# FFN loop: the quantised hidden block transposed by one DMA per row block instead of on TensorE

## Chip, cores and metric

The kernel runs on one core of a Trainium2 chip. The metric is the device time of one execution in microseconds. Engine names: TensorE (PE), VectorE (DVE), ScalarE (ACT), GpSimd (POOL) and SyncE (SP), which here only issues DMAs.

## What is computed

Two transformer-like layers over x of shape (8, 256, 512): gated cross-attention (an mLSTM form), a gated FFN with quantised activations and ternary weights, a second gated cross-attention, and a gated bit-sliced linear layer. The change lies in the FFN stage (D_FF is 2048):

```python
def rmsnorm(x):
    return x * jax.lax.rsqrt(jnp.mean(x * x, axis=-1, keepdims=True) + 1e-06)
def activation_quant(x):
    scale = 127.0 / jnp.clip(jnp.max(jnp.abs(x), axis=-1, keepdims=True), 1e-05, None)
    return jnp.clip(jnp.round(x * scale), -128, 127) / scale
def bitlinear(x, w):      # weight_quant: w to -1, 0, 1 times mean(|w|)
    return jnp.einsum('bsi,oi->bso', activation_quant(rmsnorm(x)), weight_quant(w))
# the FFN: h = silu(bitlinear(x, w1)) * bitlinear(x, w2); out = bitlinear(h, w3)
x = x + jnp.tanh(g_ffn[0]) * FFN(_layernorm(x, axis=-1), w1, w2, w3)
```

## The kernel before

The program has four phases, one per layer half. `phase2` is the FFN. It works through NT = 16 row blocks of 128 rows; x (all blocks) stays in SBUF, and the weights w1, w2 (up) and w3 (down) are there in bf16, transposed. Phase 2 runs from about 346 us to 604 us of the span.

For one row block n:
- `statistics` and `scale` (VectorE) and `norm` (GpSimd) normalise x two blocks ahead, `y_round` (ScalarE) quantises it, `x_turn` (TensorE) transposes it into a PSUM bank, `x_evac` (ScalarE) casts it to bf16.
- Four times (k = 0 to 3, 512 columns each): `up` (TensorE, L1507 and L1511) makes two products into PSUM, `silu` (ScalarE, L1414), `product` (VectorE, L1191, and the maximum of |h|, L1193), `square` with its sum (ScalarE, L1419).
- One block later: `h_sums` (VectorE, L1200), `h_norm` (GpSimd, L1330 to L1336), `h_scale` (VectorE, L1207 to L1210) give the scale `c3`; `h_round` (ScalarE, L1425, four times) multiplies h by it and adds the constant ROUND, which leaves integers of at most 127 in the low bits of an f32.
- `h_turn` (TensorE, L1519) transposes h in 16 pieces of 128x128 into two PSUM banks, `h_evac` (fills 0 and 2 on ScalarE, L1429; fills 1 and 3 on VectorE, L1215) subtracts ROUND and casts to bf16 in `hT`.
- Two blocks later: `down` (TensorE, L1527, 16 matmuls) and `residual` (VectorE, L1220), then SyncE stores the block of x in DRAM.

The blocks are software-pipelined. In `body(n)` each engine works on block n and on the leftovers of n - 1 and n - 2 in a fixed order written out by hand; engines meet only through semaphores, and each executes its own queue in order. Blocks 0, 1, 14 and 15 are written out, the others are a `Fori` loop of two blocks.

A side job runs through the same loop: for each block SyncE loads two "planes" of the last layer's weights (`load_planes`, 256 KB each), ScalarE takes their tanh (`plane_tanh`, L1434), and GpSimd sums them (`sum_planes`, L1342 to L1350), after `norm` in its order. SyncE also stages the attention weights for phase 3 (Wq in four pieces, Wo in two, 1 MB each) right after it has loaded the FFN weights.

Of the kernel before, what the change touches and what calls it, by code (L numbers as in the profile page):

```python
# [23 lines left out]
P = 128  # L24
# [29 lines left out]
def fence(eng, sem):  # L54

    eng.sem_inc(sem, 1)  # L56
# [8 lines left out]
class Core:  # L65
# [11 lines left out]
    def sb(self, ctx, name, shape, dt):  # L77
        return ctx.enter_context(self.nc.sbuf_tensor(name, shape, dt))
# [977 lines left out]
def phase2(core):  # L1056
# [3 lines left out]
    with ExitStack() as ph:  # L1060
# [3 lines left out]
        def w_up(g, k):  # L1064
# [14 lines left out]
        sil = sb("f_sil", [P, 2, SL])  # L1079
        junk = sb("f_junk", [P, 2, SL])  # L1080
        h = sb("f_h", [P, 2, FF])
        hT = sb("f_hT", [P, FC, P], BF16)
        hmax, hss = sb("f_hmax", [P, 2, NSL]), sb("f_hss", [P, 2, NSL])
# [8 lines left out]

        psA, psB, ring, psO, psX = core.bank[0:4:2], core.bank[1:4:2], core.bank[4:6], core.bank[6], core.bank[7]
        names = ("chain h_chain hmax fence pool_chain pool_h_chain pool_fence mv xc r2 cq sab y x_tr x_ev a_mm b_mm sil h sq "
                 "hs rb c3 yh h_tr ev_act ev_dve o_mm res stored staged plane_in0 plane_in1 plane_th plane_sub plane_chain plane_sum plane_out fence_sp "
                 "tail_sq tail_var tail_ln tail_exp tail w_up1 w_up2 w_up3 w_down vec_in bias_in mask_th small bias_clip bias_sign bias_made bias_out").split()
# [7 lines left out]
        def _(sp):  # L1104
# [7 lines left out]
            def turn_n(n):  # L1112
                sp.wait_ge(s["res"], n + 1)
                fence(sp, s["fence_sp"])
                sp.dma_start(core.x_d[bass.ds(n, 1), :, :].rearrange("a p e -> p (a e)"), x_tile(n)).then_inc(s["stored"], 16)
                sp.wait_ge(s["stored"], 16 * (n + 1))
                fence(sp, s["fence_sp"])

# [12 lines left out]
            for k in range(NSL):  # L1131
                sp.dma_start_transpose(w3T[:, 4 * k:4 * k + 4, :], core.wq_d[2][:, k * SL:(k + 1) * SL]).then_inc(s["w_down"], 16)
            for g in range(NKV):
                sp.dma_start(wq_place(core.pool32)[:, :, g * GD:(g + 1) * GD],
                             t["L1_xattn_Wq"].rearrange("(c p) n -> p c n", p=P)[:, :, g * GD:(g + 1) * GD]).then_inc(s["staged"], 16)
            for g in range(2):
                load_wo(core, sp, g).then_inc(s["staged"], 16)

            def turn_i(i):
                for p in range(2):  # L1140
                    sp.wait_ge(s["plane_sub"], 2 * i + p + 1)
                    fence(sp, s["fence_sp"])
                    load_planes(2 * i + 2 + p, p)
                    turn_n(2 * i + p)

            turn_i(0)
            sp.wait_ge(s["bias_made"], 1)
            sp.dma_start(core.gb_d.rearrange("(p c) -> p c", c=EC), br[:]).then_inc(s["bias_out"], 16)
            with sp.Fori(1, NT // 2 - 1) as i:
                turn_i(i)  # L1150
            turn_n(NT - 2)
            sp.wait_ge(s["plane_sum"], NT)
            sp.dma_start(core.wsum_d, wsum[:]).then_inc(s["plane_out"], 16)
            turn_n(NT - 1)
            sp.wait_ge(s["plane_out"], 16)
            sp.wait_ge(s["bias_out"], 16)
# [3 lines left out]
        def _(dve):  # L1160
# [51 lines left out]

            def h_evac(n, f):
                dve.wait_ge(s["h_tr"], 4 * n + f + 1)
                dve.tensor_scalar(hT[:, 4 * f:4 * f + 4, :], ring[1][:].rearrange("p (c n) -> p c n", c=4), -ROUND, None,  # L1215
                                  ALU.add).then_inc(s["ev_dve"], 1)

# [5 lines left out]
            def body(n, p, down, prev, nxt, norm):  # L1223
                if prev is not None:
                    h_sums(prev, 1 - p)
                if norm is not None:
                    statistics(norm)
                if prev is not None:
                    h_scale(prev, 1 - p)
                if nxt is not None:  # L1230
                    dequantise(nxt, 1 - p)
                product(n, p, 0)
                if down is not None:
                    residual(down, p)
                product(n, p, 1)
                if prev is not None:
                    h_evac(prev, 1)
                if norm is not None:
                    scale(norm)
                product(n, p, 2)  # L1240
                if prev is not None:
                    h_evac(prev, 3)
                product(n, p, 3)
# [41 lines left out]
            last_add()  # L1285
            body(0, 0, None, None, 1, 2)
            body(1, 1, None, 0, 2, 3)
            with dve.Fori(1, NT // 2 - 1) as i:
                body(2 * i, 0, 2 * i - 2, 2 * i - 1, 2 * i + 1, 2 * i + 2)
                body(2 * i + 1, 1, 2 * i - 1, 2 * i, 2 * i + 2, 2 * i + 3)  # L1290
            body(NT - 2, 0, NT - 4, NT - 3, NT - 1, None)
            body(NT - 1, 1, NT - 3, NT - 2, None, None)
            h_sums(NT - 1, 1)
            h_scale(NT - 1, 1)
            residual(NT - 2, 0)
            for f in (1, 3):
                h_evac(NT - 1, f)
            residual(NT - 1, 1)
# [98 lines left out]
        def _(act):  # L1397
# [29 lines left out]
            def h_evac(n, f):  # L1427
                act.wait_ge(s["h_tr"], 4 * n + f + 1)
                act.activation(hT[:, 4 * f:4 * f + 4, :], ring[0][:].rearrange("p (c n) -> p c n", c=4), ACT.Copy,  # L1429
                               bias=-ROUND).then_inc(s["ev_act"], 1)  # L1430

# [4 lines left out]
            def body(n, p, prev, nxt, norm):  # L1436
# [48 lines left out]
            for q in range(NSL):  # L1485
                h_round(NT - 1, 1, q)
            for f in (0, 2):
                h_evac(NT - 1, f)

        @block.tensor  # L1490
        def _(pe):
# [21 lines left out]

            def h_turn(n, p, fills):
                for f in fills:
                    pe.wait_ge(s["yh"], 4 * n + f + 1)
                    pe.wait_ge(s["ev_dve"] if f % 2 else s["ev_act"], 2 * n + f // 2)
                    for c in range(4):
                        mm = pe.transpose(ring[f % 2][:, c * P:(c + 1) * P], h[:, p, (4 * f + c) * P:(4 * f + c + 1) * P], core.ident[:])  # L1519
                    mm.then_inc(s["h_tr"], 1)  # L1520

            def down(n):
                pe.wait_ge(s["res"], n)
                pe.wait_ge(s["ev_act"], 2 * n + 2)
                pe.wait_ge(s["ev_dve"], 2 * n + 2)
                for c in range(FC):
                    mm = pe.matmul(psO[:], hT[:, c, :], w3T[:, c, :], start=(c == 0), stop=(c == FC - 1))  # L1527
                mm.then_inc(s["o_mm"], 1)

            def body(n, p, down_n, prev, nxt):  # L1530
# [12 lines left out]

            x_turn(0)
            body(0, 0, None, None, 1)
            body(1, 1, None, 0, 2)
            pe.wait_ge(s["w_down"], 16 * NSL)
            with pe.Fori(1, NT // 2 - 1) as i:
                body(2 * i, 0, 2 * i - 2, 2 * i - 1, 2 * i + 1)
                body(2 * i + 1, 1, 2 * i - 1, 2 * i, 2 * i + 2)  # L1550
            body(NT - 2, 0, NT - 4, NT - 3, NT - 1)
            body(NT - 1, 1, NT - 3, NT - 2, None)
            down(NT - 2)
            h_turn(NT - 1, 1, range(4))
            down(NT - 1)
# [762 lines left out]
```

## Time and profile before

| | |
|---|---|
| Time, median of 3 runs | 1358.5 us (1355.78 to 1359.34) |
| The profiled execution: its time | 1361.28 us |
| its span in the profile | 1359.6 us |
| TensorE busy / mean granted clock | 90% / 0.974 of 2.4 GHz |
| VectorE, ScalarE, GpSimd busy | 68%, 57%, 45% |
| First and last matmul of phase 2 | 354.5 us, 601.1 us |
| Landing of a 1 MB piece of Wq / Wo | 8.9 us / 10.6 us |

Busy shares are those of the whole span; TensorE's busy time is modelled at its ends, so that 90% isn't 90% of its peak. Times in the rows further down are microseconds from the span's start.

### The profile page before, as it was taken

To read this page: it belongs to the slowest core of one execution; us is meant where nothing else is said; L and a number is where in the kernel's file an instruction comes from. 1 tells how busy PE (TensorE), PEld (TensorE's weight loads), DVE (VectorE), ACT (ScalarE), POOL (GpSimd) and SP (SyncE) were. 2 spreads that over 40 slices of the span, in tenths; PEclk is the share of its full clock that TensorE was granted. 3 is DMA by queue.
4 is the path that set the end of the run, shared out by engine and by line. 5 is a ranking of instruction groups with operands and counts; after the bars stand their busy time and mean duration, and the time that the engine had idled before them with its cause. 6 is when DMAs were issued, how large, how long until landed. Compare 5 with 4: busy or idle time off the path is not lost. (4 is left out here: it accounts for less than half of the span.)

```text
span 1359.6 us, 23426 instructions
## 1 busy us (share of the span) xinstructions
PE 1228.4 (90%) x7370; PEld 968.2 (71%) x7370; DVE 923.7 (68%) x1850; ACT 772.3 (57%) x1800; POOL 618.1 (45%) x636
## 2 busy tenths in 40 slices
PE   3899999999589998956889999999999999999688
PEld 3788888888244454435678888888888888888466
DVE  6578888874567777637667666666665666675375
ACT  3687777764367777746555554554545545455221
POOL 4224788886456566423233343333333333333143
PEclk9899999999699999989999999999999999999989
DMA  6464354432771111120300101010010101000142
GB/s 185 153 223 166 125 168 152 155 132 78 153 258 54 62 46 54 62 91 18 109 24 26 53 1 54 23 54 23 15 51 10 54 23 54 23 16 8 44 144 107
DMA packets 79425, 110.63 MB, mean 81 GB/s; under 512 B 33793, under 2 KB 37889, under 8 KB 79105
## 3 DMA queue, kind: packets, MB, share of 16 engines
q1 hardware_dynamic: 79360, 109.82, 24.9%
q8 instruction: 35, 0.57, 0.2%
q14 instruction: 30, 0.24, 0.1%
HBM read 75.20 MB, written 28.31 MB: 76 GB/s over the span
## 5 line engine op out<-in xcount | busy, mean ns | idle before, releaser
L1905 ACT ACTIVATE pr<-bank,s_nbias,q_scale 128x256 f32<-128x256 f32 x256 | 141.2, 562 | 208.0 <-DVE s_nbias L1738 208.0
L1834 POOL TENSOR_TENSOR pr<-pr,p_rden 128x512 f32<-128x512 f32 x64 | 99.0, 1547 | 193.7 <-DVE p_rden L1742 193.7
L1830 POOL TENSOR_TENSOR q_scale<-q_me,neg_half 128x4 f32<-128x4 f32 x64 | 64.7, 1012 | 121.6 <-DVE q_me L1721 121.6
L1750 DVE TENSOR_TENSOR pT_lo<-bank,pT_hi 128x512 fp32r<-128x512 f32 x128 | 82.3, 685 | 50.9 <-ACT pT_hi L1914 49.1
L1823 POOL TENSOR_TENSOR q_sq<-q_raw 128x512 f32<-128x512 f32 x64 | 67.1, 1049 | 105.7 <-ACT q_raw L1893 105.7
L438 DVE SCALAR_TENSOR_TENSOR D<-bank,D 128x384 f32<-128x384 f32 x128 | 70.2, 553 | 65.7 <-PE bank L961 57.4
L1742 DVE RECIPROCAL p_rden<-p_den 128x4 f32<-128x4 f32 x64 | 11.4, 178 | 152.2 <-ACT pr L1905 152.2
L1966 PE MATMUL bank<-wo_hi,oT_hi 128*128 128x512 f32 x256 | 102.8, 401 | 9.3 <-DVE wo_lo L1687 7.1
L1966 PE MATMUL bank<-wq_hi,a_xT_hi 128*128 128x512 f32 x256 | 106.5, 416 | 1.7 <-DVE a_xT_lo L1706 1.7
L1966 PE MATMUL bank<-wo_hi,oT_lo 128*128 128x512 f32 x256 | 101.8, 398 | 0.0
L1966 PE MATMUL bank<-wo_lo,oT_hi 128*128 128x512 f32 x256 | 101.8, 398 | 0.0
L1966 PE MATMUL bank<-wq_hi,a_xT_lo 128*128 128x512 f32 x256 | 101.6, 397 | 0.0
L1966 PE MATMUL bank<-pool_r,a_xT_hi 128*128 128x512 f32 x256 | 101.2, 396 | 0.0
L887 PE MATMUL bank<-pool_r,cT_hi 128*128 128x512 f32 x256 | 92.7, 425 | 2.3 <-DVE l_abs L395 2.3
L633 POOL TENSOR_SCALAR_AFFINE_SELECT D<-D 128x512 f32<-128x512 f32 x64 | 43.0, 672 | 100.6 <-ACT D L758 100.2
L1893 ACT ACTIVATE q_raw<-bank 128x512 f32<-128x512 f32 x64 | 38.3, 599 | 86.7 <-PE bank L1966 86.7
L1732 DVE TENSOR_REDUCE s_nmax<-bank 128x2 f32<-128x512 f32 x128 | 82.0, 682 | 0.0
L1966 PE MATMUL bank<-k_hi,qT_hi 128*128 128x256 f32 x256 | 77.1, 301 | 1.5 <-DVE qT_lo L1725 1.5
L2011 PE MATMUL bank<-ident,pr 128*128 128x128 f32 x512 | 66.7, 273 | 8.8 <-DVE pr L1744 8.3
L626 POOL TENSOR_SCALAR w_stage_int<-w_stage 128x1024 bf16<-128x1024 f32 x24 | 71.2, 2973 | 6.0 <-DVE w_stage L494 6.0
L2011 PEld LDWEIGHTS bank<-ident,pr 128*128 128x128 f32 x512 | 58.8, 140 | 20.0 <-DVE pr L1744 10.6
L1966 PE MATMUL bank<-k_hi,qT_lo 128*128 128x256 f32 x256 | 72.3, 282 | 0.0
(291 smaller groups left out, 3805.1 us busy)
## 6 DMA issues: line engine op xcount, KB each, us to landing
w_stage<-in_L_ffn_w SPq DMA_DIRECT2D x48, 512.0 KB, 3.9
w_int_scratch<-w_stage_int SPq DMA_DIRECT2D x24, 256.0 KB, 2.3
x_res<-in_x SPq DMA_DIRECT2D x8, 512.0 KB, 6.0
ctx_in<-in_ctx SPq DMA_DIRECT2D x8, 512.0 KB, 5.4
kT_scratch<-kT_out SPq DMA_DIRECT2D x8, 512.0 KB, 3.6
v_scratch<-v_out SPq DMA_DIRECT2D x8, 512.0 KB, 4.8
planes<-in_L_ffn_pweight SPq DMA_DIRECT2D x16, 256.0 KB, 2.8
planes<-in_L_ffn_nweight SPq DMA_DIRECT2D x16, 256.0 KB, 3.0
```

Of the source, the lines that this page charges most:

```text
L438: dve.scalar_tensor_tensor(out=d, in0=psS[i][:, 0:BLK], scalar=DH ** -0.5, in1=d, op0=ALU.mult, op1=ALU.mult).then_inc(s["C_rdy"], 1)
L626: pool.tensor_scalar(w_int[c % 2], w_buf[(NC + c) % 3], -ROUND, None, ALU.add).then_inc(s["w_int"], 1)
L633: pool.affine_select(out=d, in_=d, compare_op=ALU.is_ge, fill=0.0, base=0, pattern=[[0, 4], [1, P]], channel_multiplier=-1).then_inc(s["D_ ...
L887: mm = pe.matmul(out, *passes[k], start=(k == 0), stop=(k == len(passes) - 1))
L1732: last = dve.tensor_reduce(nmax[:, 2 * j:2 * j + 2], psS[j][:].rearrange("p (h t) -> p h t", h=2), AX.X, ALU.max, negate=True)
L1750: dve.tensor_tensor(pT_lo[:, j, :], psP[j][:], pT_hi[:, j, :].bitcast(F32), ALU.subtract).then_inc(s["p_lo"], 1)
L1823: pool.tensor_tensor(q_sq[:], q_raw[:], q_raw[:], ALU.mult).then_inc(s["q_sq"], 1)
L1830: pool.tensor_tensor(q_scale[:, p, :], q_me[:], core.neg_half[:, 0:GH], ALU.pow).then_inc(s["q_rs"], 1)
L1834: pool.tensor_tensor(pr[:, GH // 2:], pr[:, GH // 2:], rden[:, GH // 2:].unsqueeze(2).to_broadcast([P, GH // 2, S]), ALU.mult).then_inc(s[ ...
L1905: last = act.activation(pr[:, h, :], psS[h // 2][:, (h % 2) * S:(h % 2 + 1) * S], ACT.Exp, bias=nbias[:, h:h + 1], scale=q_scale[:, p, h:h ...
L1966: mm = pe.matmul(out, a_, b_, start=(start and k == 0), stop=(stop and k == n - 1))
L2011: mm = pe.transpose(psP[j][:, h * P:(h + 1) * P], pr[:, h, j * P:(j + 1) * P], core.ident[:])
```

## The change

For each row block, h is cast by one VectorE operation from SBUF to SBUF (`h_cast`, ROUND subtracted, into the single buffer `hq`, bf16) and one DMA transpose issued by SyncE writes `hT`, which now has two buffers. `h_turn` and both `h_evac` are gone. `down` moves behind `up` 2 in TensorE's order and `residual` behind product 2 in VectorE's. SyncE's queue is rewritten: per block it waits for `hq`, transposes, loads planes, stores the previous block of x without waiting for the store, and in blocks 2 to 7 issues one piece of the attention weights. All block loops are written out instead of `Fori`. `square` writes its unused output into the `sil` buffer that it follows, instead of into `junk`.

```diff
-        junk = sb("f_junk", [P, 2, SL])
-        hT = sb("f_hT", [P, FC, P], BF16)
+        hq = sb("f_hq", [P, FF], BF16)
+        hT = sb("f_hT", [P, 2, FC, P], BF16)
...
             def turn_n(n):
                 sp.wait_ge(s["res"], n + 1)
-                fence(sp, s["fence_sp"])
                 sp.dma_start(core.x_d[bass.ds(n, 1), :, :].rearrange("a p e -> p (a e)"), x_tile(n)).then_inc(s["stored"], 16)
-                sp.wait_ge(s["stored"], 16 * (n + 1))
-                fence(sp, s["fence_sp"])
...
-            for g in range(NKV):
-                sp.dma_start(wq_place(core.pool32)[:, :, g * GD:(g + 1) * GD],
-                             t["L1_xattn_Wq"].rearrange("(c p) n -> p c n", p=P)[:, :, g * GD:(g + 1) * GD]).then_inc(s["staged"], 16)
-            for g in range(2):
-                load_wo(core, sp, g).then_inc(s["staged"], 16)
...
+            def h_turn(n, p):
+                sp.wait_ge(s["hq"], n + 1)
+                sp.dma_start_transpose(hT[:, p], hq[:]).then_inc(s[f"hT{p}"], 16)
+
+            for n in range(NT):
+                h_turn(n, n % 2)
+                if n + 2 < NT:
+                    sp.wait_ge(s["plane_sub"], n + 1)
+                    load_planes(n + 2, n % 2)
+                if n == 1:
+                    sp.wait_ge(s["bias_made"], 1)
+                    sp.dma_start(core.gb_d.rearrange("(p c) -> p c", c=EC), br[:]).then_inc(s["bias_out"], 16)
+                if n >= 1:
+                    turn_n(n - 1)
+                if 2 <= n < NKV + 4:
+                    stage_weights(n - 2)
...
-            def h_evac(n, f):
-                dve.wait_ge(s["h_tr"], 4 * n + f + 1)
-                dve.tensor_scalar(hT[:, 4 * f:4 * f + 4, :], ring[1][:].rearrange("p (c n) -> p c n", c=4), -ROUND, None,
-                                  ALU.add).then_inc(s["ev_dve"], 1)
+            def h_cast(n, p):
+                dve.wait_ge(s["yh"], NSL * (n + 1))
+                if n >= 1:
+                    dve.wait_ge(s[f"hT{1 - p}"], 16 * ((n - 1) // 2 + 1))
+                dve.tensor_scalar(hq[:], h[:, p, :], -ROUND, None, ALU.add).then_inc(s["hq"], 1)
...
                 product(n, p, 0)
-                if down is not None:
-                    residual(down, p)
                 product(n, p, 1)
                 if prev is not None:
-                    h_evac(prev, 1)
+                    h_cast(prev, 1 - p)
                 if norm is not None:
                     scale(norm)
                 product(n, p, 2)
-                if prev is not None:
-                    h_evac(prev, 3)
+                if down is not None:
+                    residual(down, p)
                 product(n, p, 3)
...
             h_scale(NT - 1, 1)
+            h_cast(NT - 1, 1)
             residual(NT - 2, 0)
-            for f in (1, 3):
-                h_evac(NT - 1, f)
             residual(NT - 1, 1)
...
-                act.activation(junk[:, k % 2, :], h[:, p, k * SL:(k + 1) * SL], ACT.Square,
+                act.activation(sil[:, k % 2, :], h[:, p, k * SL:(k + 1) * SL], ACT.Square,
...
-                if prev is not None:
-                    h_evac(prev, 0)
...
-                if prev is not None:
-                    h_evac(prev, 2)
...
             def down(n):
                 pe.wait_ge(s["res"], n)
-                pe.wait_ge(s["ev_act"], 2 * n + 2)
-                pe.wait_ge(s["ev_dve"], 2 * n + 2)
+                pe.wait_ge(s[f"hT{n % 2}"], 16 * (n // 2 + 1))
...
                 up(n, p, 0)
-                if down_n is not None:
-                    down(down_n)
                 up(n, p, 1)
                 if nxt is not None:
                     x_turn(nxt)
-                if prev is not None:
-                    h_turn(prev, 1 - p, (0, 1))
                 up(n, p, 2)
-                if prev is not None:
-                    h_turn(prev, 1 - p, (2, 3))
+                if down_n is not None:
+                    down(down_n)
                 up(n, p, 3)
```

## Rows read from the trace of the kernel before

**Rows 1.** The page, busy time, share of the span and instructions of each engine.
```profile
PE 1228.4 (90%) x7370; PEld 968.2 (71%) x7370; DVE 923.7 (68%) x1850; ACT 772.3 (57%) x1800; POOL 618.1 (45%) x636
```

**Rows 2.** Timeline of VectorE, ten row blocks apart: start, duration, engine, line, operation [idle before].
```profile
408.05 0.21 DVE L1207 TENSOR_SCALAR f_m<-f_hm,f_rb 128x1 f32<-128x1 f32 x1 [1.00 <-POOL f_rb L1336]
...
549.09 0.21 DVE L1207 TENSOR_SCALAR f_m<-f_hm,f_rb 128x1 f32<-128x1 f32 x1 [0.98 <-POOL f_rb L1336]
```

**Rows 3.** Stretch of one row block: length, busy time (instructions) of each engine, clock, DMA.
```profile
450.37:464.47 14.10, 12.94 (x70) 6.85 (x68) 10.52 (x25) 10.53 (x21) 8.70 (x15) 1.00 0.17 56
```

**Rows 4.** Timeline from product 3 of one block to product 3 of the next.
```profile
460.60 0.69 DVE L1191 TENSOR_TENSOR f_h<-f_sil,bank 128x512 f32<-128x512 f32 x1 [0.50 <-ACT f_sil L1414]
...
460.92 3.62 PE L1527 MATMUL bank<-w3T,f_hT 128*128 128x512 bf16 x16
461.33 0.63 ACT L1419 ACTIVATE f_junk<-f_h 128x512 f32<-128x512 f32 x1 [0.75 <-DVE f_h L1191]
...
465.47 0.68 DVE L1191 TENSOR_TENSOR f_h<-f_sil,bank 128x512 f32<-128x512 f32 x1
...
468.95 0.69 DVE L1191 TENSOR_TENSOR f_h<-f_sil,bank 128x512 f32<-128x512 f32 x1 [1.42 <-ACT f_sil L1414]
...
469.53 1.28 POOL L1342 TENSOR_TENSOR planes<-planes 128x512 f32<-128x512 f32 x1
...
470.27 0.68 DVE L1215 TENSOR_SCALAR f_hT<-bank 128x512 bf16<-128x512 f32 x1
...
470.87 0.68 DVE L1174 TENSOR_REDUCE f_amax<-f_xc 128x1 f32<-128x512 f32 x1
...
472.20 0.69 DVE L1191 TENSOR_TENSOR f_h<-f_sil,bank 128x512 f32<-128x512 f32 x1
...
472.28 0.72 ACT L1402 ACTIVATE f_y<-f_xc,f_cq 128x512 f32<-128x512 f32 x1 [1.22 <-DVE f_cq L1179]
...
473.38 0.62 ACT L1419 ACTIVATE f_junk<-f_h 128x512 f32<-128x512 f32 x1
...
474.70 0.69 DVE L1191 TENSOR_TENSOR f_h<-f_sil,bank 128x512 f32<-128x512 f32 x1 [0.50 <-ACT f_sil L1414]
```

**Rows 5.** Waits from 400 to 585 us: waiter <- releaser, total us, times, longest us.
```profile
DVE f_h L1191 <- ACT f_sil L1414: 24.7, 25, 1.7
...
DVE f_h L1191 <- PE bank L1511: 0.5, 1, 0.5
```

**Rows 6.** Instructions of three VectorE lines: count, shortest/median/longest ns, first and last start.
```profile
L418 DVE TENSOR_SCALAR ms<-M_row x8: 273/1758/1760, 35.2 to 299.7; 16x256 bf16<-16x256 f32 x8
...
L494 DVE TENSOR_SCALAR w_stage<-w_stage x24: 683/690/1134, 133.3 to 306.4; 128x1024 f32<-128x1024 f32 x24
...
L1687 DVE TENSOR_TENSOR wo_lo<-w_stage,wo_hi x4: 2293/2293/2293, 642.8 to 682.0; 128x2048 fp32r<-128x2048 f32 x4
```

**Rows 7.** Timeline of phase 1, GpSimd and VectorE side by side.
```profile
109.07 1.92 POOL L609 TENSOR_TENSOR h_n<-h_raw,h_rsi 128x1024 f32<-128x1024 f32 x1 [0.57 <-DVE h_rsi L472]
109.37 1.76 DVE L418 TENSOR_SCALAR ms<-M_row 16x256 bf16<-16x256 f32 x1
```

**Rows 8.** SyncE's weight transposes (L1130) with their landings, then landings of plane loads (L1109).
```profile
L1130 SPq DMA_TRANSPOSE w1T<-w_int_scratch x6: 1943/2424/3951, 351.9 to 365.2; - x6
...
DMA to landing us min/median/max: 4.6/5.2/6.5
...
DMA to landing us min/median/max: 2.7/2.9/11.3
```

**Rows 9.** Timeline of the end of phase 2.
```profile
590.03 2.56 ACT L1425 ACTIVATE f_h<-f_h,f_c 128x512 f32<-128x512 f32 x4 [2.25 <-DVE f_c L1209]
...
596.03 5.03 PE L1527 MATMUL bank<-w3T,f_hT 128*128 128x512 bf16 x16 [0.88 <-DVE f_hT L1215]
```

**Rows 10.** Block 0: TensorE's wait in the timeline, and the stretch in which its clock fell (columns of rows 3).
```profile
365.98 1.06 PE L1507 MATMUL bank<-w1T,f_xqT 128*128 128x512 bf16 x4 [2.95 <-ACT f_sil L1414]
...
366.00:370.00 4.00, 2.75 (x8) 0.78 (x8) 3.20 (x7) 2.97 (x7) 3.21 (x5) 0.60 1.12 210
```

More of the change, by code:

```diff
@@ L1091, in phase2 @@
         wsum = sb("plane_sum", [P, EC * E])
-        psA, psB, ring, psO, psX = core.bank[0:4:2], core.bank[1:4:2], core.bank[4:6], core.bank[6], core.bank[7]
+        psA, psB, psO, psX = core.bank[0:4:2], core.bank[1:4:2], core.bank[6], core.bank[7]
         names = ("chain h_chain hmax fence pool_chain pool_h_chain pool_fence mv xc r2 cq sab y x_tr x_ev a_mm b_mm sil h sq "
-                 "hs rb c3 yh h_tr ev_act ev_dve o_mm res stored staged plane_in0 plane_in1 plane_th plane_sub plane_chain plane_sum plane_out fence_sp "
+                 "hs rb c3 yh hq hT0 hT1 o_mm res stored staged plane_in0 plane_in1 plane_th plane_sub plane_chain plane_sum plane_out fence_sp "
                  "tail_sq tail_var tail_ln tail_exp tail w_up1 w_up2 w_up3 w_down vec_in bias_in mask_th small bias_clip bias_sign bias_made bias_out").split()
@@ L1132, in _, with stage_weights @@
                 sp.dma_start_transpose(w3T[:, 4 * k:4 * k + 4, :], core.wq_d[2][:, k * SL:(k + 1) * SL]).then_inc(s["w_down"], 16)
-            for g in range(NKV):
-                sp.dma_start(wq_place(core.pool32)[:, :, g * GD:(g + 1) * GD],
-                             t["L1_xattn_Wq"].rearrange("(c p) n -> p c n", p=P)[:, :, g * GD:(g + 1) * GD]).then_inc(s["staged"], 16)
-            for g in range(2):
-                load_wo(core, sp, g).then_inc(s["staged"], 16)
[L1139 to L1151, printed above, removed]
+            def stage_weights(k):
+                if k < NKV:
+                    cols = slice(k * GD, (k + 1) * GD)
+                    sp.dma_start(wq_place(core.pool32)[:, :, cols], t["L1_xattn_Wq"].rearrange("(c p) n -> p c n", p=P)[:, :, cols]
+                                 ).then_inc(s["staged"], 16)
+                else:
+                    load_wo(core, sp, k - NKV).then_inc(s["staged"], 16)
+            def h_turn(n, p):
[13 more added lines that the diff above has]
+                    stage_weights(n - 2)
             sp.wait_ge(s["plane_sum"], NT)
@@ L1154, in _ @@
             turn_n(NT - 1)
+            sp.wait_ge(s["stored"], 16 * NT)
             sp.wait_ge(s["plane_out"], 16)
@@ L1285, in _ @@
             last_add()
[L1286 to L1292, printed above, removed]
+            for n in range(NT):
+                body(n, n % 2, n - 2 if n >= 2 else None, n - 1 if n >= 1 else None, n + 1 if n + 1 < NT else None,
+                     n + 2 if n + 2 < NT else None)
             h_sums(NT - 1, 1)
             h_scale(NT - 1, 1)
+            h_cast(NT - 1, 1)
             residual(NT - 2, 0)
-            for f in (1, 3):
-                h_evac(NT - 1, f)
             residual(NT - 1, 1)
@@ L1425, in h_round @@
                 act.activation(v, v, ACT.Copy, scale=c3[:], bias=ROUND).then_inc(s["yh"], 1)
[L1427 to L1430, printed above, removed]
             def plane_tanh(n, i, p):
@@ L1486, in _ @@
                 h_round(NT - 1, 1, q)
-            for f in (0, 2):
-                h_evac(NT - 1, f)
         @block.tensor
@@ L1512, in up, with body @@
                 mm.then_inc(s["b_mm"], 1)
[L1514 to L1520, printed above, removed]
             def down(n):
                 pe.wait_ge(s["res"], n)
-                pe.wait_ge(s["ev_act"], 2 * n + 2)
-                pe.wait_ge(s["ev_dve"], 2 * n + 2)
+                pe.wait_ge(s[f"hT{n % 2}"], 16 * (n // 2 + 1))
                 for c in range(FC):
-                    mm = pe.matmul(psO[:], hT[:, c, :], w3T[:, c, :], start=(c == 0), stop=(c == FC - 1))
+                    mm = pe.matmul(psO[:], hT[:, n % 2, c, :], w3T[:, c, :], start=(c == 0), stop=(c == FC - 1))
                 mm.then_inc(s["o_mm"], 1)
-            def body(n, p, down_n, prev, nxt):
+            def body(n, p, down_n, nxt):
                 up(n, p, 0)
-                if down_n is not None:
-                    down(down_n)
                 up(n, p, 1)
@@ L1536, in body @@
                     x_turn(nxt)
-                if prev is not None:
-                    h_turn(prev, 1 - p, (0, 1))
                 up(n, p, 2)
-                if prev is not None:
-                    h_turn(prev, 1 - p, (2, 3))
+                if down_n is not None:
+                    down(down_n)
                 up(n, p, 3)
             x_turn(0)
[L1545 to L1552, printed above, removed]
+            for n in range(NT):
+                if n == 2:
+                    pe.wait_ge(s["w_down"], 16 * NSL)
+                body(n, n % 2, n - 2 if n >= 2 else None, n + 1 if n + 1 < NT else None)
             down(NT - 2)
-            h_turn(NT - 1, 1, range(4))
             down(NT - 1)
```

## The prediction

> **What bounds the kernel now.** I read the page first and the row blocks of the FFN loop last. The page says that TensorE is busy for 90% of the span and VectorE for 68% [rows 1]. That invites the reading that anything taken off TensorE comes back as time, so the next view has to be one of the stage itself. The loop over row blocks is perfectly regular: the same instruction starts at 408.05 and, ten blocks later, at 549.09 [rows 2], so a block takes 14.10 us. In one such block TensorE is busy 12.94 us, VectorE 10.52, ScalarE 10.53, GpSimd 8.70 [rows 3]. None is full; something goes round a ring.
>
> The ring is in the timeline of one block [rows 4]. The four products (VectorE, L1191) are its milestones; I call their starts P0 to P3. Block by block:
> - P3 to P0, 460.60 to 465.47, 4.87 us: product, square (ScalarE 461.33), its sum, four small GpSimd operations, three VectorE scalars up to c3, the next block's product 0.
> - P0 to P1, 465.47 to 468.95, 3.48 us: with c3 ScalarE rounds the previous block's h four times (2.56, as in [rows 9]), squares, makes silu 1; product 1 waits 1.42 us for it.
> - P1 to P2, 468.95 to 472.20, 3.25 us: pure VectorE work in order: product 1, its maximum, h_evac 1 (470.27), amax (470.87), three scalars, product 2.
> - P2 to P3, 472.20 to 474.70, 2.50 us: ScalarE work in order: y_round (472.28), h_evac 2, square 2 (473.38), silu 3, and product 3 waits for it.
> The sum is 14.10, the period. TensorE is in none of the four parts. The waits say the same [rows 5]: over the loop product waits 24.7 us for silu and 0.5 for a matmul. TensorE's 90% is a consequence, not the bound.
>
> **The change, part by part.**
>
> *Removed from TensorE:* 16 transposes per block. They are off the ring, so 0 us. TensorE keeps 48 matmuls of 512 columns. Sixteen of them take 3.62 us from the first's start to the last's end [rows 4], 0.22 each, so 48 are 10.4 us, a group of four 0.87, and the x transposes add some 0.5: 11 us of a 14 us period.
>
> *Removed from ScalarE:* h_evac 0 and 2. The first lies in P1 to P2, where VectorE decides: 0. The second lies in P2 to P3 and is on the ring: y_round to square 2 was 1.10. Now square 2 needs only y_round and product 2, which it follows by 0.73 as square 3 follows product 3 (461.33 after 460.60), then 1.32 from square to product 3 (473.38 to 474.70). P2 to P3 becomes 2.05, so **-0.45 us**.
>
> *residual moves* from behind product 0, where VectorE then idles 1.42 us for silu 1 [rows 4], to behind product 2. Product and maximum take 1.32 us of VectorE time (as 468.95 to 470.27), residual 0.66 more: 1.98, just under the 2.05 that ScalarE needs. So it costs nothing, with 0.07 us to spare; its cover is gone if it is longer. In its old place it saves nothing, since P1 waits for ScalarE.
>
> *h_evac 1 and 3 leave VectorE, h_cast comes.* h_evac 3 sat in P2 to P3 and is replaced by the residual. h_evac 1 in P1 to P2 held VectorE for 0.60 us (470.27 to 470.87) and h_cast takes its place, on the ring. Its form, 128x2048 f32 in SBUF to bf16, isn't in this trace. The 16x256 f32 to bf16 of L418 takes 273 ns at its shortest and the 128x1024 f32 of L494 683 [rows 6]: 768 more elements cost 410 ns, 0.53 ns each, so 2048 elements take 683 + 0.53 x 1024 = **1.22 us**. The upper bound is L1687, 2048 elements of a two-input operation, at 2.29 us [rows 6]. I take 1.22, since both rows are of the same operation with one input in SBUF and one of them has the same types. But L418 usually takes 1758 ns: it then starts while a GpSimd operation of 1.92 us runs, and ends 0.14 us after that one's end (109.07 + 1.92 = 110.99; 109.37 + 1.76 = 111.13) [rows 7]. Such an operation is held until the GpSimd instruction under way ends, and then needs its elements' time only. In our block GpSimd runs L1342 from 469.53 to 470.81, i.e. 0.58 to 1.86 us after P1, fixed to the ring by the norm chain, and h_cast is due 1.32 after P1. So it is held to 1.86, streams 2048 x 0.53 = 1.08, ends at 2.94, and amax starts at about 2.86 instead of 1.92: **+0.94 us**. Unheld it would be 1.32 + 1.22 - 0.08 = 2.46: +0.54. GpSimd's next operation starts 1.1 us later; it is busy for 8.70 us of 14.10 [rows 3], and those 5.4 idle us cover that.
>
> *Period:* 14.10 + 0.94 - 0.45 = 14.59. This holds for blocks 1 to 13, which have a cast and a norm: 13 x 0.49 = **+6.4**. Blocks 14 and 15 have no norm, GpSimd is through early and the cast unheld: 2 x (0.54 - 0.45) = **+0.2**.
>
> *The DMA transpose.* Weight transposes of the same size (512x512 bf16, 512 KB) from DRAM take SyncE 2.42 us each and land 5.2 us after issue (4.6 to 6.5), while ten of them are issued in a row [rows 8]. From SBUF none is shown. The bounds are those of the plain 256 KB plane loads, 2.7 at the shortest and 11.3 at the longest [rows 8]. I take 5.2, the same operation and size. What must it fit? h_cast ends 2.94 after P1; the down product that reads hT comes one block later behind up 2. That group's second half needs the product 0 of its own block (0.75 after P0), so TensorE reaches down at P0 + 1.6. That is 14.59 - 3.48 - 2.94 + 1.6 = 9.8 us later, and down may slip 2.9 us more before up 3 delays silu 3. So a landing within 12 us costs nothing. hq is single: the next cast comes 13 us after this one's end, which also holds. On SyncE's queue, plane_sub, res and the weight piece stand behind the hq wait in the order in which they become true anyway; a 1 MB piece is issued after residual, 10 us ahead of the next transpose. The later down: h_cast and down lie in different blocks now, residual stays one block behind as before.
>
> Here a rule of the Trainium skill speaks against the change. Its page "VectorE: DVE Perf Modes", section "The three transpose paths", gives 390 ns for a 128x128 bf16 transpose on TensorE and 1309 ns by the DMA crossbar. By that figure sixteen in series would be an estimated 21 us, far over the slack; by the row they come at 2.42 us for sixteen blocks. By the skill's figure the total would come out about where rival 2 puts it; the sum goes by the row.
>
> *Staging moved, fences and store waits dropped, Fori unrolled:* the 6 MB were issued behind the weight transposes, and nothing waited for them; no instruction starts differ between looped and unrolled blocks. 0 us; a gain isn't excluded, but no row carries one.
>
> *The tail* is where the transpose isn't hidden. Before, the last h_round ends at 592.59 (590.03 + 2.56) and the last down starts at 596.03, 3.44 later [rows 9]. Now cast 1.22, issue 0.1 (as residual to store), landing 5.2, 0.1: 6.6, so +3.2 (+2.6 with a landing of 4.6, +4.5 with 6.5). TensorE idles about 7 us ahead of it. It ran the last down in 5.03 us [rows 9], between the 3.62 of 2.4 GHz and the 16 x 512 / 1.2 GHz = 6.8 of the lower clock. I take 5.8: +0.8. Tail: **+4.0**.
>
> *Sum:* 6.4 + 0.2 + 4.0 = +10.6 on the profiled execution's 1361.3 (its span is 1359.6). That run is 0.2% above the median of 1358.5; the same +10.6 on the median is **1369**, +0.8%.
>
> **Rivals.** "No change" means within 0.3%, 4.1 us, about what a measurement of this kernel can tell.
> 1. *TensorE is the bound after all* (ends faster). For it: 12.94 of 14.10 us busy. If it set the pace, its 11 us of work plus the 1.2 us in which it idles now [rows 3] give a period of 12.2, 13 x -1.9 + 4.2 = -21, 1338. Against: no product waits for a matmul. It decides once a block is shorter by over (4.0 + 4.1) / 13 = 0.6 us. 11%.
> 2. *The transpose from SBUF is slow.* Below 12 us of landing it costs nothing, beyond that the period is the landing plus 1.6 (cast and two handovers). Sixteen blocks taken one after the other at four times the row, 4 x 5.2 = 20.8 us, give 22.4, +8.3 x 13 = +108, 1477. For: its source is SBUF, which no row shows. Against: [rows 8]. 10%.
> 3. *h_cast at one element a cycle*: 2.29, unheld; amax 1.32 + 2.29 - 0.08 = 3.53, +1.61 - 0.45 = +1.16 a block: 15.1, with blocks 14 and 15 and the tail +22, 1381. 8%.
> 4. *The cast isn't held and the tail short*: 13 x 0.09 + 0.2 + 2.6 = +4.0, 1362.5, no change. For: it meets GpSimd in one instruction only. 12%.
> 5. *TensorE's clock falls in the loop.* It fell to 1.2 GHz in block 0, where TensorE had idled 2.95 us for silu [rows 10]; the longest idle I get is 1.7 us (up 2's second half). A fall of some us is covered by 3 us of slack; at 1.2 GHz throughout, 48 matmuls take 20.5 and the period is 22: 1369 to 1466. 6%.
> The forecast keeps 53%.
>
> **Numbers.** The forecast's own range: held partly or wholly (+0.3 to +0.7 a block), tail 3.4 to 6.5: 1366 to 1375. The range 1360 to 1386 adds rivals 3 and 4 and the low end of 5, together about 78%; it leaves out 1 and 2. Faster 0.11 (rival 1), no change 0.12 (rival 4), slower 0.77.
>
> **What would show it.** Right: a period near 14.6 with P1 to P2 at 4.2 and P2 to P3 at 2.05; h_cast about 1.6 us long by the profile and ending 1.1 after L1342; transposes landing in 5 us with no wait at down; about 7 us between the last h_round and down. Wrong: a period under 14 with products waiting for matmuls before (1), a wait for hT at L1527 or at h_cast (2), a cast of 2.3 us (3), clock below full in the loop (5).

## The result and the profile after

After: 1364.97 us, median of 4 runs (1364.19 to 1366.52). Before, run on the same chip: 1357.76 us (1355.78 to 1359.34). The ratio is 1.0055, 95% interval 1.0038 to 1.0073: slower by 7.2 us, where the forecast said 1369 and +10.6. The profiled execution took 1364.19 us, its span is 1362.5.

The page after, its busy times (busy us, share of the span, instructions):

```profile
PE 1204.3 (88%) x7097; PEld 936.8 (69%) x7114; DVE 924.1 (68%) x1834; ACT 757.9 (56%) x1768; POOL 627.7 (46%) x636
```

TensorE is 24 us and ScalarE 14 us less busy than in [rows 1], and the kernel is slower. The stretch of one row block, with the columns of [rows 3]:

```profile
461.38:475.89 14.51, 11.26 (x52) 4.87 (x52) 10.78 (x24) 9.67 (x19) 9.54 (x15) 1.00 0.54 153
```

TensorE has lost 1.68 us of work to [rows 3], and the block is 0.41 us longer. The same block in the timeline, lines of after that answer to [rows 4] (L1196 is the product, L1223 the cast, L1142 SyncE's transpose, L1227 the residual):

```profile
462.38 0.68 DVE L1196 TENSOR_TENSOR f_h<-f_sil,bank 128x512 f32<-128x512 f32 x1
...
465.85 0.69 DVE L1196 TENSOR_TENSOR f_h<-f_sil,bank 128x512 f32<-128x512 f32 x1 [2.07 <-ACT f_sil L1414]
...
466.42 1.27 POOL L1342 TENSOR_TENSOR planes<-planes 128x512 f32<-128x512 f32 x1
...
467.17 1.60 DVE L1223 TENSOR_SCALAR f_hq<-f_h 128x2048 bf16<-128x2048 f32 x1
...
467.77 1.90 POOL L1345 TENSOR_TENSOR planes<-planes,plane_w 128x512 f32<-128x512 f32 x1
...
468.70 0.67 DVE L1179 TENSOR_REDUCE f_amax<-f_xc 128x1 f32<-128x512 f32 x1
...
468.80 1.93 SPq L1142 DMA_TRANSPOSE f_hT<-f_hq  x1
...
469.98 0.68 DVE L1196 TENSOR_TENSOR f_h<-f_sil,bank 128x512 f32<-128x512 f32 x1
...
471.30 0.74 DVE L1227 SCALAR_TENSOR_TENSOR x_res<-bank,f_out_s,x_res 128x512 f32<-128x512 f32 x1
...
472.04 0.69 DVE L1196 TENSOR_TENSOR f_h<-f_sil,bank 128x512 f32<-128x512 f32 x1
...
476.89 0.68 DVE L1196 TENSOR_TENSOR f_h<-f_sil,bank 128x512 f32<-128x512 f32 x1
```

The starts of the five products give the ring:

| us | before | forecast | after |
|---|---|---|---|
| P3 to P0 | 4.87 | 4.87 | 4.85 |
| P0 to P1 | 3.48 | 3.48 | 3.47 |
| P1 to P2 | 3.25 | 4.19 | 4.13 |
| P2 to P3 | 2.50 | 2.05 | 2.06 |
| period | 14.10 | 14.59 | 14.51 |

Products still wait for the silu and hardly for a matmul; the lines answer to [rows 5], 400 to 585 us:

```profile
DVE f_h L1196 <- ACT f_sil L1414: 27.2, 13, 2.3
...
DVE f_h L1196 <- PE bank L1500: 0.7, 1, 0.7
```

All casts and all transposes of after (count: shortest/median/longest ns, first and last start), and the transposes' landings:

```profile
L1223 DVE TENSOR_SCALAR f_hq<-f_h x16: 1216/1596/1610, 377.7 to 593.1; 128x2048 bf16<-128x2048 f32 x16
...
L1142 SPq DMA_TRANSPOSE f_hT<-f_hq x16: 1317/1856/2838, 379.2 to 594.4; - x16
...
DMA to landing us min/median/max: 4.2/4.3/5.2
```

The end of phase 2, lines that answer to [rows 9], with the first work of phase 3, which was at 605.18 before:

```profile
589.86 0.21 DVE L1212 TENSOR_SCALAR f_m<-f_hm,f_rb 128x1 f32<-128x1 f32 x1 [2.24 <-POOL f_rb L1336]
...
590.55 2.56 ACT L1425 ACTIVATE f_h<-f_h,f_c 128x512 f32<-128x512 f32 x4 [2.25 <-DVE f_c L1214]
...
593.14 1.23 DVE L1223 TENSOR_SCALAR f_hq<-f_h 128x2048 bf16<-128x2048 f32 x1 [2.44 <-ACT f_h L1425]
...
598.81 1.61 PE L1507 MATMUL bank<-w3T,f_hT 128*128 128x512 bf16 x4 [5.11 <-DMA f_hT<-f_hq]
...
604.14 0.75 DVE L1227 SCALAR_TENSOR_TENSOR x_res<-bank,f_out_s,x_res 128x512 f32<-128x512 f32 x1 [9.11 <-PE bank L1507]
...
607.99 1.91 ACT L1843 ACTIVATE wq_hi<-pool 128x2048 fp32r<-128x2048 f32 x1 [14.88 <-PEq L99]
```

From the last h_round's end to the last down there are 5.70 us (598.81 - 593.11), 3.44 before.

The two spans differ by 2.9 us only, since the profiled execution of before reached the first product of the FFN at 366.05 and that of after at 360.25, with the same code ahead of it; the other profiled executions below reach it between 360.0 and 361.8. So I compare by stage. Behind the FFN the two are alike, 754.4 us (1359.6 - 605.18) and 754.5 (1362.5 - 607.99). From that first product to phase 3 it is 239.1 us before (605.18 - 366.05) and 247.7 after (607.99 - 360.25): +8.6, inside the interval of the ratio (+5 to +10 us). By the scale c of each block (L1207 before, L1212 after) it divides thus: thirteen periods with a cast and a norm, 377.83 to 563.25 before and 371.86 to 563.33 after, **+6.05**; the two without a norm, **+0.44**; from the last c to phase 3, 15.84 and 18.13, **+2.3**; block 0, -0.2. The +0.44 isn't the change's own price: in after one of these two blocks takes 13.62 us at a granted clock of 0.87, and its product 3 waits for a matmul, while in experiment 4, with the same order of work, it takes 12.92 at full clock (before had 13.05).

```profile
563.33:576.95 13.62, 11.96 (x48) 5.02 (x48) 8.33 (x19) 9.17 (x18) 4.68 (x9) 0.87 0.39 96
...
573.01 0.69 DVE L1196 TENSOR_TENSOR f_h<-f_sil,bank 128x512 f32<-128x512 f32 x1 [0.70 <-PE bank L1500]
```

```profile
564.65:577.57 12.92, 11.35 (x61) 6.08 (x61) 8.33 (x19) 9.06 (x18) 4.69 (x9) 1.00 0.39 90
```

### The profile page after: what moved, and what is told of

Same layout as the page of the kernel before. It is cut to its first block and busy times, and to the rows that moved or that the text cites. A ratio compares the mean times of both kernels' runs of the same rounds, so it can differ in the third digit from the quotient of the medians.

```text
span 1362.5 us, 22354 instructions
## 1 busy us (share of the span) xinstructions
PE 1204.3 (88%) x7097; PEld 936.8 (69%) x7114; DVE 924.1 (68%) x1834; ACT 757.9 (56%) x1768; POOL 627.7 (46%) x636
## 5 line engine op out<-in xcount | busy, mean ns | idle before, releaser
L1500 PE MATMUL bank<-w1T,f_xqT 128*128 128x512 bf16 x189 | 53.1, 404 | 25.0 <-DVE f_h L1196 24.9
L1982 PEld LDWEIGHTS bank<-ident,pr 128*128 128x128 f32 x512 | 58.8, 140 | 20.3 <-DVE pr L1715 10.6
```

The costliest lines, as they stand in the source:

```text
L1500: mm = pe.matmul(psB[k % 2][:], xqT[:, p, c, :], w_up(1, k)[:, c, :], start=(c == 0), stop=(c == EC - 1))
L1982: mm = pe.transpose(psP[j][:, h * P:(h + 1) * P], pr[:, h, j * P:(j + 1) * P], core.ident[:])
```

## Experiments

All edits are to after unless said otherwise, and each ratio is against runs of before on the same chip. The chips differ a little (the medians of before lie between 1355.4 and 1357.8 us), so versions are compared by their ratios and by stretches of their profiles. After's ratio is 1.0055 (1.0038 to 1.0073).

**1. The cast one product earlier.** In P0 to P1 VectorE idles 2.07 us for the silu; behind product 1 the cast lies on the ring.

```diff
                 product(n, p, 0)
-                product(n, p, 1)
                 if prev is not None:
                     h_cast(prev, 1 - p)
+                product(n, p, 1)
```

> One edit to the changed kernel: h_cast stands before product 1 in VectorE's order, where VectorE idles 2.07 us waiting for silu 1, instead of behind it. My theory (the ring of products; the cast costs what it holds up between product 1 and product 2): P0 to P1 grows from 3.47 to about 3.6 us (h_round ends at P0 + 2.25, the cast is held by the second x operation of GpSimd until P0 + 2.57 and ends 1.08 later), P1 to P2 falls from 4.13 to about 2.65, the rest stays: a period of 13.1 to 13.2 us instead of 14.51, and 1365 - 13 x 1.4 - 1 = about 1346, faster than both kernels. Rival 1, TensorE or its clock is the bound: the period stays near 14.5, since TensorE's order is untouched. Rival 2, the DMA transpose or the single hq buffer is in the way: a wait for hT appears at h_cast or at down and the period stays above 14.

Measured: 1346.26 us (1345.68 to 1348.02), ratio 0.9927 (0.9911 to 0.9944). The timeline of one block:

```profile
442.46 0.68 DVE L1196 TENSOR_TENSOR f_h<-f_sil,bank 128x512 f32<-128x512 f32 x1
...
443.98 1.04 POOL L1317 TENSOR_TENSOR f_xc<-f_xc,f_rstd 128x512 f32<-128x512 f32 x1 [0.18 <-POOL f_xc L1315]
444.75 1.36 DVE L1223 TENSOR_SCALAR f_hq<-f_h 128x2048 bf16<-128x2048 f32 x1 [0.89 <-ACT f_h L1425]
...
446.03 0.68 DVE L1196 TENSOR_TENSOR f_h<-f_sil,bank 128x512 f32<-128x512 f32 x1
...
455.79 0.68 DVE L1196 TENSOR_TENSOR f_h<-f_sil,bank 128x512 f32<-128x512 f32 x1
```

P0 to P1 is 3.57, P1 to P2 2.60 and the usual period 13.11; the thirteen periods take 174.84 us where after has 191.47. The cast costs 0.10 here (it takes 1.36 us); in P1 to P2 it cost 1.53 (4.13 - 2.60). So the place of the cast is what makes the change slower, and the DMA transpose keeps pace with a shorter block. TensorE has less room in it: two periods are longer, 14.58 us at a granted clock of 0.77 and 13.62 at 0.87, and in both product 3 waits for a matmul (1.04 and 0.52 us).

**2. The same cast without GpSimd beside it.** GpSimd starts its sum of planes only after VectorE's last scalar of the norm, behind the cast.

```diff
                 pool.wait_ge(s["plane_th"], n + 1)
+                if 1 <= n <= NT - 4:
+                    pool.wait_ge(s["cq"], n + 4)
...
-            with pool.Fori(1, NT // 2 - 1) as i:
+            for i in range(1, NT // 2 - 1):
```

> The changed kernel, with GpSimd's plane sums of blocks 1 to 12 made to wait until VectorE has finished the scalars behind h_cast (its loop written out for that); no work is left out. My theory (h_cast is held by the GpSimd instruction under way): h_cast falls from 1.60 to 1.22 us in the loop, P1 to P2 from 4.13 to 3.75, the period from 14.51 to about 14.12, the total by 12 x 0.38 = 4.6 us to about 1360. Rival: the 1.60 us has another cause (memory traffic of the DMA, the width of the operation): the cast stays at 1.60 and the total at 1365. If GpSimd, now later, becomes late for the next h_norm, P3 to P0 grows instead; it should be through 0.5 us before.

Measured: 1360.56 us (1358.67 to 1361.19), ratio 1.0037 (1.0024 to 1.0049). The timeline from product 1:

```profile
464.18 0.69 DVE L1196 TENSOR_TENSOR f_h<-f_sil,bank 128x512 f32<-128x512 f32 x1 [2.07 <-ACT f_sil L1416]
...
465.50 1.22 DVE L1223 TENSOR_SCALAR f_hq<-f_h 128x2048 bf16<-128x2048 f32 x1
...
466.63 0.68 DVE L1179 TENSOR_REDUCE f_amax<-f_xc 128x1 f32<-128x512 f32 x1
...
467.93 0.68 DVE L1196 TENSOR_TENSOR f_h<-f_sil,bank 128x512 f32<-128x512 f32 x1
...
468.15 1.28 POOL L1344 TENSOR_TENSOR planes<-planes 128x512 f32<-128x512 f32 x1 [3.46 <-DVE f_cq L1184]
```

The cast takes 1.22 us and P1 to P2 is 3.75: of the +0.88 in after, 0.50 are what the unheld cast costs in h_evac's place and 0.38 are GpSimd's hold. The thirteen periods take 187.14 us, 4.33 less than in after. The two ratios differ by 0.18%, and their intervals overlap, so the profile carries this and not the total.

**3. Before, with the loops written out.** This is the one part of the change that could act on every instruction. (The change writes out the loops of SyncE, VectorE and TensorE; those of ScalarE and GpSimd are still `Fori` in after, so "all block loops" above is too wide.) In `before`, for SyncE, VectorE, TensorE and also ScalarE:

```diff
-            with dve.Fori(1, NT // 2 - 1) as i:
+            for i in range(1, NT // 2 - 1):
```

> The kernel before with its four Fori loops of this phase on SyncE, VectorE, ScalarE and TensorE written out, nothing else. My theory: no change, 1358, since looped and written-out blocks had the same steps; at most the 0.24 us that every fourth block of the changed kernel loses between two VectorE scalars shows here too (3 x 0.24 = 0.7 us). Rival: writing out the loops costs or gives back some us by itself, and the net of the change hides it: over 1361 or under 1355.

Measured: 1357.93 us (1355.01 to 1362.12), ratio 1.0015 (1.0004 to 1.0027), period 14.11. The ratio puts it at +2 us (0.15%), at most 3.7 us of the 7. The loop doesn't carry them: its thirteen periods take 185.49 us, 185.42 in before. From the first product to phase 3 its profile has 240.4 us for 239.1, and the difference is the last down, 6.41 us at a granted clock of 0.56, where before has 5.03 at 0.71; that is one execution of each.

**4. TensorE given work back.** Sixteen further transposes per block of a constant tile, about the TensorE time of `h_turn`, without its waits and evictions.

```diff
...
+            def extra(k, fills):
+                for f in fills:
+                    for c in range(4):
+                        pe.transpose(ring[f % 2][:, c * P:(c + 1) * P], core.ones[:], core.ident[:])
...
                     x_turn(nxt)
+                extra(0, (0, 1))
                 up(n, p, 2)
+                extra(1, (2, 3))
```

> The changed kernel with 16 transposes of a constant 128x128 tile per block put back on TensorE (8 before up 2, 8 before down), into the two free PSUM banks that nobody reads: TensorE's work is what it was, its waits and the evictions are not. My theory (TensorE is off the ring, with 3 us of slack a block): period 14.5, total 1365, within 2 us. Rival (TensorE's time counts): 16 x 0.106 = 1.7 us a block, +24 us, 1389. If the small clock dips in the loop matter, more TensorE activity would remove them and gain up to 1 us.

Measured: 1364.82 us (1363.99 to 1366.11), ratio 1.0064 (1.0047 to 1.0081), the period 14.52. Four periods of it, with the columns of [rows 3]:

```profile
446.60:504.90 58.30, 51.61 (x274) 26.95 (x273) 43.12 (x96) 38.69 (x77) 38.13 (x61) 1.00 0.57 162
```

TensorE is busy for 12.9 of 14.6 us again (51.61 / 4 of 58.30 / 4) and nothing moves. What the change takes off TensorE is worth nothing here.

**5 and 6. The transpose made longer.** Each transpose is issued two times (5) or four times (6) in series, each after the one before has landed. The edit shown is that of 6; 5 has 1 in place of each 3.

```diff
...
                 sp.wait_ge(s["hq"], n + 1)
+                for j in range(3):
+                    sp.dma_start_transpose(hT[:, p], hq[:]).then_inc(s["delay"], 16)
+                    sp.wait_ge(s["delay"], 16 * (3 * n + j + 1))
                 sp.dma_start_transpose(hT[:, p], hq[:]).then_inc(s[f"hT{p}"], 16)
```

> The changed kernel with every transpose of h done twice, one after the other (SyncE waits for the first to land, then issues the one that counts): hT lands 8.7 instead of 4.3 us after the cast. My theory (a landing within 12 us is covered, in the tail it isn't): the period stays 14.5, with no wait for hT in the loop; only the tail grows, by 4.4 us: about 1369. Rival (the transpose or the single hq buffer sets the period of the changed kernel): +4.4 us in each of 13 blocks, over 1420.

> The same with four transposes in series, a landing of about 17.5 us, beyond the 12 us of slack. My theory (beyond the slack the period is the landing plus cast and handovers, 1.6): a period of about 19.2, so 13 x 4.7 = 61 and 13 in the tail: about 1440, with waits for hT at h_cast. If instead only down's place matters and not hq, the period would be 17.5 + 1.9 = 19.4: the same within what can be told, but the wait would stand at TensorE's down. Rival (the transpose is off the ring at any length): 1379.

Measured, twice: 1370.37 us (1369.44 to 1371.3), ratio 1.0112 (1.0091 to 1.0134), in two runs, the period 14.52 and no wait for hT in the loop; the time is in the last period (13.78 us, 12.91 in after) and the tail. Four times: 1473.23 us in a single run. The waits of that run from 400 to 585 us, and a stretch of two blocks:

```profile
PE bank L1510 <- DMA f_hT<-f_hq: 66.2, 8, 12.0
...
DVE f_hq L1226 <- DMA f_hT<-f_hq: 41.0, 8, 8.9
ACT f_sil L1417 <- PE bank L1499: 24.5, 9, 3.3
```

```profile
448.17:493.62 45.45, 25.70 (x103) 10.82 (x105) 21.17 (x48) 19.57 (x38) 17.33 (x30) 0.77 0.85 174
```

The first three of each four transposes (L1143), and the three blocks from 588.04 on:

```profile
DMA to landing us min/median/max: 4.2/4.3/11.2
```

```profile
588.04:643.80 55.76, 39.19 (x154) 16.47 (x157) 31.65 (x71) 29.35 (x57) 28.60 (x46) 0.85 0.73 155
```

So the slack is real and ends between 9 and 17 us: about 4.3 us of landing cost nothing, nor do two in a row. Beyond it the chain of transposes sets the period at once. Four landings of 4.3 and 1.6 make 18.8 us, and the three blocks from 588.04 on take 18.6 each (55.76 / 3), when no weight piece is left to load. The six blocks between 448 and 588 are dearer, 22.7 us in the stretch shown (45.45 / 2) and from 20.9 to 26.5 singly. For each of these six blocks SyncE issues a 1 MB weight piece ahead of the transposes (the first at 435.79, the last at 551.62), and landings go up to 11.2 us; the granted clock is 0.77 in the stretch, and silu also waits for the up product. The extra time goes with the weight pieces, but no run separates these causes.

**7. The attention weights back ahead of the loop.**

```diff
+            for k in range(NKV + 2):
+                stage_weights(k)
...
-                if 2 <= n < NKV + 4:
-                    stage_weights(n - 2)
```

> The changed kernel with the 6 MB of attention weights issued in one go ahead of the block loop, as before the change. The prediction took the moved staging as 0. By my theory of the ring that holds only as long as a transpose lands within the slack: the first h transpose, due at 379, now queues behind loads that landed until about 398, hT of block 0 comes at about 400, h_cast of block 1 (due 394) waits 6 us and down in block 2 (due 391) 9 us; later blocks are as before. So +6 to +7 us once: 1371. Rival (DMA traffic of the loads doesn't hold the transposes up): 1365.

Measured: 1366.26 us (1365.67 to 1366.47), ratio 1.0081 (1.0065 to 1.0098); by the ratios that is 3.5 us above after, with overlapping intervals. From the first product to phase 3 the profile has 248.5 us, 247.7 in after. My theory of a loss of some 6 us missed. The first transpose does land late:

```profile
L1145 SPq DMA_TRANSPOSE f_hT<-f_hq x16: 1328/1891/10697, 379.1 to 594.0; - x16
...
DMA to landing us min/median/max: 4.3/4.4/12.8
```

12.8 us is the longest landing, shorter than the 21 I had reckoned with: issued at 379.06, it is there at about 391.9. TensorE waits 0.51 us for it (its down starts at 392.32), no cast does, and the loop's c at 388.19 and 403.07 stands where it does in after (388.31, 403.07): the slack swallowed it. It was just reached, and the run doesn't show what a later landing costs.

**8. Experiment 1 with the last block in four pieces.** The last block's cast and transpose are cut at 512 columns, so that they follow h_round and down starts on the first piece.

```diff
-            h_cast(NT - 1, 1)
+            dve.wait_ge(s["hT0"], 16 * (NT // 2))
+            for f in range(4):
+                dve.wait_ge(s["yh"], NSL * (NT - 1) + f + 1)
+                dve.tensor_scalar(hq[:, SL * f:SL * (f + 1)], h[:, 1, SL * f:SL * (f + 1)], -ROUND, None, ALU.add).then_inc(s["hq"], 1)
...
+            def last_turn():
+                for f in range(4):
+                    sp.wait_ge(s["hq"], NT + f)
+                    sp.dma_start_transpose(hT[:, 1, 4 * f:4 * f + 4, :], hq[:, SL * f:SL * (f + 1)]).then_inc(s["hT" + "abcd"[f]], 16)
...
```

> The kernel with the early cast, and for the last row block cast and transpose in four pieces of 512 columns, each right behind its h_round, down waiting for each piece by itself. My theory (the tail is serial: round 2.6, cast 1.2, landing 4.3, down 5.3): piece 3 is cast 0.5 us after the last round and lands some 3 us later, when the matmuls of the first pieces are done; down ends about 8.5 us after the first h_round instead of 13.5: 4 to 5 us off 1346, 1341 to 1342. Rival (a small transpose lands as late as a large one, or four of them queue): 1345.

Measured: 1342.01 us (1341.18 to 1344.61), ratio 0.9908 (0.9888 to 0.9927). Its median is the lowest here, though its interval still overlaps that of experiment 1. Its tail:

```profile
571.82 2.56 ACT L1436 ACTIVATE f_h<-f_h,f_c 128x512 f32<-128x512 f32 x4 [2.24 <-DVE f_c L1222]
572.64 2.63 DVE L1307 TENSOR_SCALAR f_hq<-f_h 128x512 bf16<-128x512 f32 x4 [0.68 <-ACT f_h L1436]
573.67 5.13 SPq L1147 DMA_TRANSPOSE f_hT<-f_hq  x4
...
576.24 1.87 PE L1521 MATMUL bank<-w3T,f_hT 128*128 128x512 bf16 x4 [5.10 <-DMA f_hT<-f_hq]
...
581.77 0.75 DVE L1235 SCALAR_TENSOR_TENSOR x_res<-bank,f_out_s,x_res 128x512 f32<-128x512 f32 x1 [5.84 <-PE bank L1521]
```

From the start of h_round to the last residual it is 9.95 us (581.77 - 571.82), where experiment 1 has 14.09 (587.20 - 573.11) and after 13.59 (604.14 - 590.55): 4.1 us less than the version it is built on, whose median is 4.2 us higher. Each piece lands 2.4 to 2.5 us after its issue.

**9. Down and residual at their old places.**

```diff
                 up(n, p, 0)
+                if down_n is not None:
+                    down(down_n)
                 up(n, p, 1)
...
                 up(n, p, 2)
-                if down_n is not None:
-                    down(down_n)
...
                 product(n, p, 0)
+                if down is not None:
+                    residual(down, p)
                 product(n, p, 1)
...
                 product(n, p, 2)
-                if down is not None:
-                    residual(down, p)
```

> After, with TensorE's down product and VectorE's residual back at the places in the block that they had before; cast and DMA transpose as in after. My theory: the ring of the block (P0 to P3, product starts) is set by ScalarE's SiLUs between the third and the fourth product, and by the cast held by GpSimd between the second and third; TensorE's down product has slack on either side of its place, and the transpose, which lands 4.3 us after it is issued, is there in time at the old place too. The residual (0.74 us) then lies in the 2.07 us in which VectorE waits for the SiLU ahead of the second product. So the period stays at 14.5 us and the total at 1365 us, plus or minus 1. Rival: moving the down product was needed to hide the transpose; then TensorE waits for f_hT in each block, the up product behind it is late, and the period grows by 0.5 us or more, 1372 us or more.

Measured: 1366.85 us (1364.35 to 1369.41), ratio 1.0079 (1.0057 to 1.0101), which overlaps after's interval. The usual period is 14.54. But TensorE now does wait for the transpose in every block, 400 to 585 us:

```profile
PE bank L1507 <- DMA f_hT<-f_hq: 21.3, 13, 3.3
```

These 21.3 us cost the loop nothing, the clearest sign that TensorE isn't on its ring. My sentence that hT would be there in time was wrong, and the period I drew from it right. At the end a wait does cost: the last period is 14.63 us (577.41 to 592.04), 12.91 in after (576.95 to 589.86), +1.7.

## Why the prediction was right, and where it was off

The verdict, slower, and the main mechanism stood: TensorE has slack, the ring goes through VectorE and ScalarE, and the cast was put on VectorE's part of it. Four terms were off: the landing and the tail with it, the last two blocks, and TensorE's clock, taken as free in all blocks.

- *TensorE off the ring, 0 us.* Right (experiments 4 and 9). Rival 1 is out.
- *h_cast, +0.94.* Measured +0.88. Two guesses in it held: 1216 ns unheld for a forecast 1.22 us, and 1.60 when it meets L1342. In after it ends 1.08 us behind L1342's end (468.77 and 467.69), in experiment 1 1.09 behind L1317's (446.11 and 445.02), for a forecast 1.08. Experiment 2 takes the meeting away and 0.38 us with it. The Trainium skill's page "SBUF — State Buffer", section "SBUF: two separate sides", tells of a port pair that a VectorE operation in a 2-port mode and a GpSimd operation lock against each other for a whole instruction; the trace agrees, in that the cast behind L1342 and L1345 behind the cast (1.90 us, 1.04 in experiment 1) are both long by about what is left of the other.
- *P2 to P3, -0.45.* Measured -0.44, with the residual in it: it ends at 472.04, when product 3 starts, so its cover was just enough, as forecast.
- *The period, 13 x 0.49 = +6.4.* Measured +6.05, which looks closer than it is: the usual period is +0.41, 5.3 us in thirteen. The rest has a part that I hadn't forecast: every fourth period of after is 14.75 instead of 14.51 (388.31 to 403.07, 446.63 to 461.38, 504.94 to 519.68), 0.24 us between two VectorE scalars of the norm:

```profile
454.90 0.16 DVE L1182 RECIPROCAL f_rm<-f_m 128x1 f32<-128x1 f32 x1
455.33 0.21 DVE L1184 TENSOR_SCALAR f_cq<-f_rm,f_r 128x1 f32<-128x1 f32 x1 [0.27 <-DVE f_rm L1182]
```

 It isn't there in experiment 3 (no DMA transpose, loops written out), nor in experiment 9, which has both, so unrolling and transpose together aren't enough for it. It isn't TensorE's clock either, 1.00 in the second of the three and 0.88 in the others. Its cause is open; it is worth under 1 us in all.
- *Blocks 14 and 15, +0.2.* Measured +0.44, of which 0.7 are the fall of the clock in one of them. Without it (experiment 4, 564.65 to 590.48) they take 25.83 us for 26.09 before, -0.26. The missed step: the unheld cast was priced at +0.54 against a P1 to P2 with a norm in it. Here P1 to P2 has no norm and took 2.15 before (567.73 to 569.88); with the cast it takes 2.45 (567.80 to 570.25), +0.30, less than the 0.43 that P2 to P3 gives back.
- *The transpose hidden in the loop.* Right in what it decided: in after TensorE waits for hT twice, 8.8 us in all, both for the last two downs. The slack of 12 us is borne out roughly: two landings in a row (8.6 us) are covered, a single one of 12.8 costs TensorE 0.5 us and the loop nothing, four (17.2) aren't; its edge wasn't measured. The landing was mis-sized: 4.3 us for 5.2. By the 1309 ns per 128x128 of the Trainium skill's "VectorE: DVE Perf Modes", section "The three transpose paths", sixteen would be an estimated 21 us; the trace shows 4.3 for all sixteen, and the measurement decides. Rival 2 would have been right about the kind of damage: experiment 6 has the landing plus 1.6 as its period, 18.6 us, where the queue is free of weight pieces. That its busier blocks take 22.7, near the rival's 22.4, is chance.
- *The tail, +4.0: the mis-sized term that mattered.* Measured +2.3. The landing gave back 0.9 of the forecast 6.6 us (5.70 measured), and down ran in 5.3 us (598.81 to 604.11, granted clock 0.68) where I took 5.8, against 5.03 in [rows 9] (0.71): before has a lowered clock there too. This second part is no more than one execution: the same last down takes 4.93 us in experiment 2, 5.81 in 1 and 4 and 6.27 in 7. With -0.35 in the loop, +0.2 in the last blocks and -0.2 in block 0 these make the difference between 10.6 and 8.6.
- *Staging, store waits, unrolling, 0.* Moving the staging is worth under 1 us by the profile of experiment 7 (248.5 and 247.7 us in the stage); its ratio leaves room for more. Unrolling is 0.5 to 3.7 us by the interval of experiment 3, and nothing in the loop. The stores' dropped waits weren't tried by themselves, nor was the new place of `square`'s output, which the prediction doesn't price; with P2 to P3 at 2.06 for a forecast 2.05 it leaves no mark in the loop.

Rival 3 fails with the 1216 ns, rival 4 with the 1.60 us cast. Rival 5 is out for the loop and not behind it: the granted clock over the thirteen periods is 0.96, and those with 0.88 are no longer (14.76 and 14.74 us) than one with 1.00 (14.75), but the fall to 0.87 after 563.33 cost the 0.7 us above. In the shorter blocks of experiments 1 and 8 such falls do lengthen the period.

## What to carry to other kernels

Find the ring of the loop by the starts of one repeating instruction, and price each edit by the interval of the ring in which its engine works: the same cast cost 1.5 us in one place and 0.1 us one product earlier, which turned +0.5% into -0.7%. Work taken off an engine that is 90% busy but outside that ring is worth nothing as long as its slack lasts, and a longer latency costs nothing until its slack is used up; look instead for where the pipeline drains, where the whole latency shows.

## What the hardware showed that I had not expected

A DMA transpose of 128x2048 bf16 from SBUF to SBUF landed 4.3 us after its issue, 0.9 sooner than those of the same size from DRAM [rows 8], and kept SyncE for 1.3 to 2.8 us. In four pieces of 512 columns SyncE needs 1.20 to 1.27 us for each, so cutting helps where the end waits and would load the queue elsewhere. And the hold goes both ways: the GpSimd operation that comes behind the cast takes 1.90 us instead of 1.04, which here fell into GpSimd's idle time.
